# Turning the next pair's rows by transposing transfers in an attention kernel

### Which function is being tuned?

```python
def _L0_xattn_ref(X, encoder_output, causal_mask, padding_mask, Wq, bq, Wk, bk, Wv, bv, Wo, bo):
    q = X @ Wq.T + bq
    k = encoder_output @ Wk.T + bk
    v = encoder_output @ Wv.T + bv
    ...
    scores = jnp.einsum('bgrqd,bgkd->bgrqk', q, k) / jnp.sqrt(jnp.float32(HD))
    scores = jnp.where(causal_mask[None, None, None, :, :], -jnp.inf, scores)
    scores = jnp.where(padding_mask[:, None, None, None, :], -jnp.inf, scores)
    w = jax.nn.softmax(scores, axis=-1)
    out = jnp.einsum('bgrqk,bgkd->bgrqd', w, v)
    ...
    return out @ Wo.T + bo
...
x = x + jnp.tanh(g_xattn[0]) * _L0_xattn_ref(_layernorm(x, axis=-1), ctx_2048, ...)
```

### What was edited?

Now ScalarE writes a float16 copy of the next pair's normalized rows, GpSimd subtracts it from them to form the low part, and SyncE issues one transposing transfer for each of the two sequences, from on-chip memory to on-chip memory, which turns both parts. The factor XS moves into the scale and shift of the normalization. The item "x" is gone from ORDER (the first pair, which START prepares, keeps it), and "k" stands in slot 5 with "q" in slot 6. SyncE packs k once q is evicted.

```diff
-ORDER = [(1, "max", -1), (3, "x", None), (5, "q", None), (6, "k", None), (8, "turn", -2), (9, "max", 0), (10, "out", -2),
+ORDER = [(1, "max", -1), (5, "k", None), (6, "q", None), (8, "turn", -2), (9, "max", 0), (10, "out", -2),
          (15, "turn", -1), (15, "v", None), (16, "out", -1)]
...
-        xhi = over("xhi", [P, KC, 2 * S], F16)
-        xlo = over("xlo", [P, KC, 2 * S], F16)
+        x16 = over("x16", [P, 2, KC, 2 * S], F16)
+        xhi, xlo = x16[:, 0], x16[:, 1]
+        xn16 = over("xn16", [P, 2, 2, D], F16)
...
                 for s in range(16):
+                    if s == 2 and jr + 1 < PAIRS:
+                        for u in range(2):
+                            alone(sp, xn_lo, j + 1)
+                            sp.dma_start(x16[:, :, :, u * S:(u + 1) * S].rearrange("p h c s -> p (h c) s"),
+                                         xn16[:, u, :, :].rearrange("p h d -> p (h d)"), transpose=True).then_inc(x_turned, 16)
                     if s == 8 and jr + 1 < PAIRS:
-                        pack_k(first(j, jr) + (INDEX["k", jr + 1] - FIRST[jr]))
+                        pack_k(first(j, jr) + (INDEX["q", jr + 1] - FIRST[jr]))
                     if s == 11 and jr + 1 < PAIRS:
                         if jr > 0:
                             sp.wait_ge(st_done, j * 16)
+                        sp.wait_ge(filled, 10)
                         place_q((jr + 1) % 2)
...
+            def low_rows(p):
+                alone(pool, xn_hi, p)
+                pool.tensor_tensor(xn16[:, :, 1, :], xn[:], xn16[:, :, 0, :], ALU.subtract).then_inc(xn_lo, 1)
+
...
+                    if s == 1 and jr + 1 < PAIRS:
+                        low_rows(j + 1)
...
                     if s == 0 and jr + 1 < PAIRS:
                         a.wait_ge(shift_ready, 1)
+                        if jr >= 1:
+                            alone(a, x_turned, j * 32)
                         normal_rows(j + 1)
+                        alone(a, xn_ready, j * 2 + 4)
+                        a.activation(xn16[:, :, 0, :], xn[:], ACT.Copy).then_inc(xn_hi, 1)
...
-                    a.activation(xn[:, u, :], X[:, b, :].rearrange("p a d -> p (a d)"), ACT.Identity, scale=rstd[:, b], bias=shift[:, b]).then_inc(xn_ready, 1)
+                    a.activation(xn[:, u, :], X[:, b, :].rearrange("p a d -> p (a d)"), ACT.Identity, scale=rstdx[:, b], bias=shift[:, b]).then_inc(xn_ready, 1)
...
-            v.scalar_tensor_tensor(shift[:, 2:B], mv[:, 2:B, 0], -1.0, rstd[:, 2:B], ALU.mult, ALU.mult).then_inc(shift_ready, 1)
+            ch.link(v.tensor_scalar(rstdx[:, 2:B], rstd[:, 2:B], XS, None, ALU.mult))
+            v.scalar_tensor_tensor(shift[:, 2:B], mv[:, 2:B, 0], -1.0, rstdx[:, 2:B], ALU.mult, ALU.mult).then_inc(shift_ready, 1)
...
                 elif what == "q":
-                    bank_free(idx, i, ("x", pr))
+                    if pr:
+                        bank_free(idx, i)
+                        pe.wait_ge(x_turned, p * 32)
+                    else:
+                        bank_free(idx, i, ("x", 0))
```

More of the change, by code:

```diff
@@ L188, in build @@
         rstd = at("rstd", [P, B], F32)
+        rstdx = at("rstdx", [P, B], F32)
         var = at("var", [P, B], F32)
@@ L390, in build @@
         mqk_ready, mkq_ready = sem("mqk_ready"), sem("mkq_ready")
+        xn_hi, xn_lo, x_turned = sem("xn_hi"), sem("xn_lo"), sem("x_turned")
         max_row = [sem(f"max_row{i}") for i in range(2)]
@@ L1084, in finish @@
                 M = small_bank(i)
-                v.wait_ge(hi_ready, p * len(PROJ) + (PROJ if pr else START).index(what) + 1)
+                v.wait_ge(hi_ready, p * len(PROJ) + (PROJ.index(what) + len(START) - len(PROJ) + 1 if pr else START.index(what) + 1))
                 if what == "x":
```

### What did one profiled run look like?

How to read it: one execution, slowest core, us unless ns; L and a number is a source line. 1 busy time by engine, 2 the same in 40 slices (tenths; PEclk the granted TensorE clock), 3 DMA queues, 4 the chain that set the end, 5 groups by cost and what they waited for, 6 DMA issues and landing times.

```text
span 779.5 us, 19034 instructions
## 1 busy us (share of the span) xinstructions
PE 680.9 (87%) x5965; PEld 460.6 (59%) x5966; DVE 511.0 (66%) x1130; ACT 438.4 (56%) x837; POOL 341.0 (44%) x338
## 2 busy tenths in 40 slices
PE   3589999999998579989999999999998999557885
PEld 2457767767765435554666666665556899334443
DVE  6878888887885884542232333324777888878885
ACT  3467887888787534434555555553343433047774
POOL 3046655656667017700334344415750566214341
PEclk9779999999999578999999999999999999759998
DMA  6633434333430004421354555536652450000001
GB/s 190 209 99 104 128 116 127 103 113 121 110 107 3 22 19 149 149 64 34 115 169 153 176 155 165 168 113 207 234 170 72 143 188 1 0 2 15 27 27 42
DMA packets 76116, 83.99 MB, mean 108 GB/s; under 512 B 28578, under 2 KB 61218, under 8 KB 76068
## 3 DMA queue, kind: packets, MB, share of 16 engines
q1 hardware_dynamic: 72996, 74.98, 31.5%
q0 software_dynamic: 3072, 8.39, 3.1%
HBM read 43.90 MB, written 29.10 MB: 94 GB/s over the span
## 4 chain that ended last, share of the span: by engine, by line
PE 58%; DVE 20%; issue 9%; ACT 7%; DMA 2%; DVEq 1%; POOL 1%; ACTq 1%; PEldq 0%; POOLq 0%; PEld 0%; SPq 0%
PE ps L1636 6%; PE ps L1637 6%; PE ps L1638 6%; PE ps L1686 5%; PE ps L1755 5%; PE ps L1688 4%; PE ps L1687 4%; DVE smax L1150 2%; PE ps L1756 2%; PE ps L1698 2%; PE ps L1563 2%; PE ps L1578 2%; PE ps L1565 2%; PE ps L1579 2%; PE ps L1543 2%
## 5 line engine op out<-in xcount | busy, mean ns | idle before, releaser
L731 POOL TENSOR_TENSOR plo<-probs,phi 128x512 f16<-128x512 f32 x96 | 116.1, 1218 | 85.0 <-ACT probs L883 84.3
L1276 DVE SCALAR_TENSOR_TENSOR act<-ps,sil 128x512 f32<-128x512 f32 x71 | 49.0, 690 | 126.1 <-ACT sil L919 126.1
L919 ACT ACTIVATE sil<-ps 128x512 f32<-128x512 f32 x71 | 42.3, 596 | 100.1 <-PE ps L1688 56.3
L880 ACT ACTIVATE phi<-ps 128x512 f16<-128x512 f32 x128 | 77.5, 606 | 35.9 <-PE ps L1579 33.1
L773 POOL TENSOR_TENSOR kvs<-wstage 128x512 f32<-128x512 f32 x32 | 42.1, 1317 | 119.9 <-DMA wstage<-in_keys 79.6
L1150 DVE TENSOR_REDUCE smax<-ps 128x4 f32<-128x512 f32 x128 | 85.8, 681 | 7.8 <-PE ps L1565 7.6
L925 ACT ACTIVATE ahi<-act 128x512 f16<-128x512 f32 x71 | 44.7, 630 | 61.9 <-DVE act L1276 61.9
L883 ACT ACTIVATE probs<-ps 128x512 f32<-128x512 f32 x128 | 77.2, 603 | 1.7 <-POOL plo L731 1.7
L1280 DVE TENSOR_TENSOR alo<-act,ahi 128x512 f16<-128x512 f32 x71 | 49.4, 696 | 43.0 <-ACT ahi L925 43.0
L1686 PE MATMUL ps<-whi,xsT 128*128 x156 | 59.8, 384 | 4.1 <-issue 3.5
L1563 PE MATMUL ps<-mqk,c 128*128 128x512 f16 x128 | 50.5, 395 | 14.8 <-issue 8.0
(11 more groups left out here) (250 smaller groups left out, 2014.7 us busy)
## 6 DMA issues: line engine op xcount, KB each, us to landing
wstage<-in_experts SPq DMA_DIRECT2D x32, 384.0 KB, 3.2
kv_rows<-kvs SPq DMA_DIRECT2D x32, 384.0 KB, 2.5
kv<-kv_rows SPq DMA_DIRECT2D x16, 768.0 KB, 4.4
y_rows<-ys SPq DMA_DIRECT2D x39, 128.0 KB, 1.7
x_rows<-zeros SPq DMA_DIRECT2D x7, 640.0 KB, 4.9
wstage<-in_experts SPq DMA_DIRECT2D x16, 192.0 KB, 2.4
ctxT<-in_ctxT SPq DMA_DIRECT2D x8, 256.0 KB, 2.7
qst<-qhi SPq DMA_DIRECT2D x16, 128.0 KB
```

The costliest lines, as they stand in the source:

```text
L731: pool.tensor_tensor(plo[:, tr % 4, :], probs[:, tr % 2, :], phi[:, tr % 4, :], ALU.subtract).then_inc(plo_ready[0], 1)
L880: a.activation(phi[:, tr % 4, :], ps[:, 2 + tr % 2, :], ACT.Exp, scale=SCALE)
```

### What were the times without the change?

| | |
|---|---|
| time, median of 3 runs (lowest to highest) | 782.79 us (781.07 to 783.29) |
| profiled execution, its own time | 781.39 us |
| its span in the profile | 779.5 us |
| busy in the span: PE, DVE, ACT, POOL | 87%, 66%, 56%, 44% |
| L731 POOL plo, mean of one | 1218 ns |
| L731 POOL, idle before it, 60 to 240 us | 69.2 us |
| L1087 DVE xlo, mean of one | 692 ns (3.5 us in 5) |
| wstage load of 384 KB, issue to landing, median | 3.2 us |
| L629 transposing transfer of the expert stage, issue to landing, median | 2.7 us |

### What happened to the run time?

New time over old: 1.0183, so slower.

The change made the kernel slower: 796.45 us (median of 4 runs, 794.99 to 798.93) against 782.64 us before (median of 4 runs, one more than in the table above). The ratio is 1.0183, 95% interval 1.0153 to 1.0213.

What follows compares the result with a forecast made beforehand. The prediction took the three compute engines as closely coupled in the seven pairs that prepare a next pair. It summed 782.8 - 5 (shorter stretch) + 2 (waiting behind SyncE's transfers) to 780 us, rounded, range 774 to 788 us.

Steps and rivals of the forecast that it cites:

- the transposes and the evictions into xhi and xlo leave the path: Seven loop pairs preparing a next pair: removing transposes (0.49 us), xhi eviction and xlo (0.69 us) gives 0.7 us each, 5 us.
- the ScalarE copy behind the normalized rows is nearly free: Next-pair preparation: the added ScalarE copy fits where ScalarE idled 1.37 us before its next exponential, so costs almost nothing.
- GpSimd's subtraction costs nothing: Next-pair preparation: one more plo-sized GpSimd subtraction (1.22 us) was given no cost, as GpSimd idles 69 of 180 us.
- the weight load leaves 1.3 us later: SyncE's queue: two transfers delay the load about 1.3 us against 1.1 us slack; 0.3 to 0.7 us per pair, 2 us.
- The forecast's own case for the other side: Seven pairs: slowed weight load or late low rows cost 1.5 us each, about 788 us; slower by over 0.3%: chance 0.31.
- a wait for turned rows in the first pair: First pair: waiting for its transposed rows costs perhaps 1 us, once.
- The forecast's fear that transfers of two-byte elements slow the weight load beside them: SyncE's transfers: two-byte elements slow the neighbouring load, one of two ways to 1.5 us more per pair, about 788 us.

### Why the kernel became slower, and where the forecast of 780 us failed

The forecast was 780 us, faster by 2.8 us; measured were 796.45 against 782.64 us, 13.8 us slower. Two causes make up the measured time. (Below, plo is the low part of the exponentials, whi and wlo are the two parts of an expert weight and qhi and qlo those of q; a step is the time between the row maxima of two slots.)

**The main cause is that the transposing transfers leave too late, and the weight load with them.** GpSimd forms the low rows of the next pair only behind slot 0's plo, though ScalarE's copy was done at 145.11 us and GpSimd sat idle until 146.23:

```profile
146.23 1.16 POOL L740 TENSOR_TENSOR plo<-probs,phi 128x512 f16<-128x512 f32 x1 [1.13 <-ACT probs L902]
147.35 1.15 POOL L744 TENSOR_TENSOR xn<-xn,xn 128x512 f16<-128x512 f32 x1
```

With the low rows put ahead of that plo, and nothing else changed, the kernel took 786.3 us instead of 796.45, so the place on GpSimd costs about 10 us. Holding only the transfers back to their late time, with the low rows early and GpSimd free, took 796.0 us. Holding only GpSimd, with the transfers early, took 789.8 us. So the late transfers are enough for the whole loss. To free GpSimd while the transfers stay late gives back nothing; to send them early while GpSimd stays held gives back 6.6 us (6.3 by the ratios). What is left is GpSimd's own share, 2.3 to 3.5 us. (By the ratios of these kernels to the kernel before, each on its own chip, 1.0073, 1.0183, 1.0184 and 1.0102, the place on GpSimd costs 8.6 us, the late transfers alone 8.7 us and the held GpSimd alone 2.3 us.) Counted from the pair's first row maximum (fifth pair), the transfers left after 3.7 us in the change, after 3.8 us when held back alone, and after 2.3 us with early low rows. They take 2.5 us of the queue, so the weight load left after 6.5, 6.7 and 5.1 us; before the change it left after 4.5 us. ScalarE's whi of slot 5 needs that load, qhi stands behind whi, VectorE's qlo waits for qhi, and the row maximum for which TensorE waits stands behind qlo. The mean steps of pairs 1 to 6, worked out from the row maxima of one execution of each kernel, show where each cause acts (us):

```
                                  slot 2->3  slot 4->5  slot 5->6
before                               3.99       2.10       1.97
k before q alone                     3.99       1.85       2.56
early low rows                       3.68       1.80       2.87
early low rows, GpSimd held          4.29       1.99       2.44
early low rows, transfers held       3.73       1.80       4.40
the change                           4.13       1.99       3.47
```

Late transfers lengthen the step from slot 5 to 6, but not by all of the 1.50 us that the change shows there: the order alone makes 0.59 us of it. A held GpSimd lengthens the step from slot 2 to 3. There VectorE's plo took 1.64 us, where it took 0.88 us with early low rows, and the row maximum stands right behind it; ScalarE's longer wait for plo is not the only way in which GpSimd's lateness costs time. The clock has no part in these pairs' loss: from 105 to 255 us it was granted at 1.00 before and after.

**The second cause is the order k before q**: alone in the kernel before it took 785.8 us against 781.5, 4.3 us. In the first pair k waits for its context, which is loaded no earlier for it, and q can no longer fill that wait; in each of the next six pairs the order cost 0.36 us. 4.3 and 10 us together give the 14 us measured. By the ratios they are 4.1 and 8.6 us of 14.3 us, and 1.6 us stay open, within the scatter of the runs. The order's place in the first pair is firm: its step from slot 4 to 5 took 2.52 us before and 5.6 to 6.1 us in all six kernels with k first.

Now the steps of the forecast.

- **That the transposes and the evictions into xhi and xlo leave the path and give 0.7 us per pair, 5 us in all: failed as a net gain.** The kernel with the whole change but early low rows (786.3 us) and the kernel before with only the new order (785.8 us) agree to 0.5 us. Between them lies the exchange itself, turned rows by transfer against turned rows by TensorE, so that exchange brought nothing measurable; the scatter of the runs, some 2 us, leaves room for a small gain, not for 5 us. Pairs 1 to 6 of the two traces show 1.3 us (165.3 against 166.6 us). The load's remaining delay probably limits it, which no run shows by itself: even with early low rows SyncE's queue, busy with the row of maxima, the context and the two transfers, ends in the weight load, and this stands in the chain of waits:

```profile
138.27 0.62 SPq L595
...
139.16 0.39 SPq L547
...
139.65 1.26 SPq L601
...
142.51 3.19 DMA wstage<-in_experts
...
146.62 0.59 ACT qhi L854
```

- **That the ScalarE copy behind the normalized rows is nearly free: right.** In the change it began at 144.48 us, and slot 0's first exponential followed at 145.02 us. Counted from the pair's first row maximum that is 0.26 us later than before, but the second exponential was no later than before, and the first slot's length stayed at 0.79 us.
- **That GpSimd's subtraction costs nothing because GpSimd is idle for 69 of 180 us: failed.** The idle time lay elsewhere. The low rows stood between two plo, and the second one came late: ScalarE's second exponential of slot 3 waited 1.17 us for it, and VectorE's plo beside it took 1.64 us. An extra subtraction at that place alone cost 3.5 us (789.8 against 786.3; 2.3 us by the ratios). One instruction earlier, in idle time, the low rows made no such wait.
- **That the weight load leaves 1.3 us later and costs 0.3 to 0.7 us a pair, 2 us in all: mechanism right, size wrong by a factor of about four.** This is the term that failed most. Counted from xn the load left 2.2 and 1.7 us later than in the pairs before (8.1 against 6.0 us in the fifth pair; 8.9 us in the fourth, 113.95 to 122.84, against 7.2). ScalarE's wait for the load was 5.5 us in six pairs, 0.9 us each, after it had been held for plo; with GpSimd free it was 11.6 us, 1.9 us each. qhi, qlo and the row maximum are queued behind it, so most of it reached TensorE: holding the transfers back in six pairs costs 8.7 to 9.7 us, about 1.5 us each. The forecast's own case for the other side, low rows that come late and cost 1.5 us in each of seven pairs, gave 788 us. It had this size right, but it kept the gain of 5 us that did not come and lacked the next point.
- **The order of k and q had no term in the sum: this omission failed, 4.3 us.** The forecast named only a wait for turned rows in the first pair. The first pair waits for the context, and the trace of before shows this: TensorE waited there 1.30 us for the context after q was done.

What isn't settled is the first pair's share. Its length was 27.4 us before and 31.9 us after, but it was also 28.3 us and 31.0 us in two kernels that are alike in the first pair (early low rows, and the same with the transfers held from the second pair on). So of the 4.5 us there some is variation between executions. The granted clock is one thing in which they differ: from 34 to 38 us it was 0.89 before, 0.50 after, 0.87 with early low rows. The first line below is of the kernel before, of that stretch (length, busy us of PE, PEld, DVE, ACT, POOL, then granted clock, DMA share, GB/s):

```profile
34.00:38.00 4.00, 1.96 (x15) 1.26 (x16) 3.77 (x7) 3.08 (x7) 0.78 (x2) 0.89 0.24 48
```

and this is the kernel after:

```profile
34.00:38.00 4.00, 4.00 (x21) 2.81 (x20) 1.11 (x2) 1.15 (x2) 0.00 (x0) 0.50 0.15 59
```

After, TensorE had stood idle for the context up to 32.05 us, and q's fourteen matmuls then ran at 1.2 GHz, 0.42 us each instead of 0.27 us. The wait did not lower the clock there, for it was 0.50 from 24 us on already; with early low rows it rose earlier behind the same wait, and why is open.

The lengths of pairs and steps rest on one traced execution of each kernel. That with early low rows was the fastest of seven (783.76 us), that with k before q alone the slowest of six (788.70 us), so differences of 1 or 2 us between these two traces are not firm.

### What carries over to other kernels?

A queue that issues in program order passes one transfer's lateness on to all behind it: before adding a transfer, follow who waits for the next one, and what in turn is queued behind that user on its engine. When two transfers share a late source, exchanging them only changes who waits; make the source early instead, here one call moved on GpSimd, worth about 9 to 10 us. Idle time of an engine counts only at the place where the new instruction is put, and a reordering that a change needs has a price of its own that should stand in the sum.

### What did the runs show of the hardware?

The transposing transfers from on-chip memory to on-chip memory held SyncE's queue for 1.23 us each (median) and landed 2.5 us after issue, with the weight loads beside them landing after 3.3 us against 3.2 us before:

```profile
L601 SPq DMA_TRANSPOSE x<-xn x14: 1194/1229/2110, 28.1 to 207.4; - x14
...
DMA to landing us min/median/max: 2.5/2.5/4.6
```

The forecast's fear that transfers of two-byte elements slow the weight load beside them did not come true: what cost was that the load was issued late behind them. The Trainium skill, "Trainium Kernel Development and Optimization", section "Key Constraints", says that issuing from several engines' queues only saves the sequencer's issue time, as all share the same 16 DMA engines. No run here issued them from another queue. The traces show only that issue time mattered in this loop: the median landing of the loads moved by 0.1 us, while the two transfers held the queue for 2.5 us.

GpSimd and VectorE slowed each other where their subtractions met. In the kernel after, the plo behind the low rows took 1.86 us, and VectorE's plo 1.64 us, where they take 1.16 and 0.68 us apart:

```profile
147.96 1.35 DVE L1176 SCALAR_TENSOR_TENSOR wlo<-wstage,whi 128x768 f32 x1 [0.78 <-ACT whi L906]
...
148.46 1.86 POOL L740 TENSOR_TENSOR plo<-probs,phi 128x512 f16<-128x512 f32 x1
...
149.24 1.64 DVE L1165 TENSOR_TENSOR plo<-probs,phi 128x512 f16<-128x512 f32 x1
```

The Trainium skill, "SBUF — State Buffer", section "SBUF: two separate sides", says that the two share a port pair which one of them holds for a whole instruction, also when VectorE reads two on-chip operands. These rows agree with it: VectorE's wlo ended at 149.3 us, GpSimd's plo 1.0 us later, at 150.3 us, and VectorE's plo 0.55 us after that, each as if it had hardly begun before the other engine was done. The meeting can be made and taken away. The change's trace has six of these VectorE plo of 1.63 us or more. With early low rows there was none over 1.01 us, and with an extra GpSimd subtraction at the old place the six were back.
